# A Mamba layer on one core: order of the skip products, place of the turned norm, engine of the decay steps

### Which function is being tuned?

```python
def _mamba2_block(x, ln_w, ln_b, in_proj_w, conv_w, conv_b, A_log, D, dt_bias, gamma, out_proj_w):
    u = _layernorm(x, ln_w, ln_b)
    zxbcdt = u @ in_proj_w.T                      # z 512, xBC 768, dt 8
    z = zxbcdt[..., :D_INNER]
    xBC = zxbcdt[..., D_INNER:D_INNER + CONV_DIM]
    dt = jax.nn.softplus(zxbcdt[..., -NHEADS:] + dt_bias)
    ...                                           # causal convolution of 4 taps on xBC
    xBC = jax.nn.silu(xc.transpose(0, 2, 1) + conv_b)
    ...                                           # xs (8 heads of 64), Bm, Cm
    dA = jnp.exp(dt * A)
    def step(state, inp):
        state = state * dA_t[:, :, None, None] + (dt_t[:, :, None] * x_t)[..., None] * B_t[:, None, None, :]
        y = jnp.einsum('bhpn,bn->bhp', state, C_t)
        return (state, y)
    ...
    y = ys.transpose(1, 0, 2, 3) + D[None, None, :, None] * xs
    y = y.reshape(Bsz, L, D_INNER) * jax.nn.silu(z)
    y = y * jax.lax.rsqrt(jnp.mean(y * y, -1, keepdims=True) + EPS) * gamma
    return x + y @ out_proj_w.T
```

### What was edited?

The four skip products of a sequence stand in a row, ahead of the wait, with one start of the bank, and the eight heads follow. The turned norm of the next group goes through the columns of the C-B bank that the 100x100 product leaves free, in part 3 of the last sequence of a group, into one of two tiles `u_t`; so VectorE normalizes in part 2, and the banks of the products alternate over groups. The `steps` are made by eight multiplications on ScalarE, behind the exponential of the decay, in place of one operation on GpSimd.

```diff
...
         normed = sb("normed", [L, GROUP, D])
-        u_t = sb("u_t", [P, KD, GL])
+        u_t = [sb(f"u_t{i}", [P, KD, GL]) for i in range(2)]
         acc = sb("acc", [P, 2, GL])
...
 
-        def proj(k):
-            return psum[:, PROJ + k % 2, 0:GL]
+        def proj(g, k):
+            return psum[:, PROJ + (g + k) % 2, 0:GL]
+
+
+        norm_t = psum[:, CB, L:L + GL]
...
                 stage_a(0, 0, part)
+                if part == GROUP - 2:
+                    head(1)
             def pair(g0, last):
...
 
-                if not (type(g) is int and g == 0):
-                    pe.wait_ge(proj_used, g * PRODUCTS - 1 + k)
                 pe.wait_ge(v_norm, g + 1)
+                if g >= 2 and k == 0:
+                    pe.wait_ge(v_cb, (g - 2) * GROUP + GROUP)
+                elif g or k:
+                    pe.wait_ge(act_u, KD * g + k)
                 for b in range(GROUP):
-                    last = pe.transpose(psum[:, PROJ + 1 - k, b * L:(b + 1) * L],
-                                        normed[:, b, k * P:(k + 1) * P], ident[0:L, 0:L])
+                    last = pe.transpose(norm_t[:, b * L:(b + 1) * L], normed[:, b, k * P:(k + 1) * P], ident[0:L, 0:L])
                 last.then_inc(pe_norm_t, 1)
...
                 if part == 0:
-                    pe.wait_ge(act_u, g + 1)
+                    pe.wait_ge(act_u, KD * (g + 1))
                 for k in PARTS[part]:
...
                     call_hooks(hooks, part, k)
-                    if k >= 2:
+                    if part == GROUP - 1 and hooks and g + 1 < GROUPS:
+                        head_half(g + 1, k - PARTS[part][0])
+                    if g * PRODUCTS + k >= 2:
...
                         for d in range(KD):
-                            last = pe.matmul(proj(k), w_in[:, d, cols:cols + P], u_t[:, d, :],
+                            last = pe.matmul(proj(g, k), w_in[:, d, cols:cols + P], u_t[g % 2][:, d, :],
                                              start=d == 0, stop=d == KD - 1)
...
                     pe.matmul(psum[:, Y, c * L:(c + 1) * L], skip[:, c, :], xbc[i][:, c, q * L:(q + 1) * L],
-                              start=True, stop=False)
-                    if c == 0:
-                        pe.wait_ge(p_mix, n + 1)
-                        pe.wait_ge(v_xdt, n + 1)
-                    for h in (2 * c, 2 * c + 1):
-                        half = HEADDIM * (h % 2)
-                        last = pe.matmul(psum[half:half + HEADDIM, Y, c * L:(c + 1) * L], x_dt[j][:, h, :], mix[j][:, h, :],
-                                         start=False, stop=True)
+                              start=c == 0, stop=False)
+                pe.wait_ge(p_mix, n + 1)
+                pe.wait_ge(v_xdt, n + 1)
+                for h in range(HEADS):
+                    half = HEADDIM * (h % 2)
+                    last = pe.matmul(psum[half:half + HEADDIM, Y, (h // 2) * L:(h // 2 + 1) * L],
+                                     x_dt[j][:, h, :], mix[j][:, h, :], start=False, stop=h >= HEADS - 2)
                 last.then_inc(pe_y, 1)
...
                 seq = slice(q * L, (q + 1) * L)
-                head = q == 0 and a_part
-                pe.wait_ge(p_steps, n + 1)
+                pe.wait_ge(act_steps, n + 1)
                 if not first:
...
                 last.then_inc(pe_decay, 1)
-                if head:
-                    head_half(g + 1, 0)
                 pe.wait_ge(v_xbc, g * KC + 2)
...
                     pe.wait_ge(v_cb, n)
+                if q == 0:
+                    pe.wait_ge(act_u, KD * min(g + 2, GROUPS))
                 pe.matmul(psum[0:L, CB, 0:L], xbc[i][:, KX, seq], xbc[i][:, KX + 1, seq],
...
                 last.then_inc(pe_xt, 1)
-                if head:
-                    head_half(g + 1, 1)
                 with_part(a_part, lambda: None if first else out(n - 1, 1 - j), lambda: mix_tokens(n, j))
...
 
+            def head_half(g, k):
+                act.wait_ge(pe_norm_t, KD * g + k + 1)
+                act.activation(u_t[g % 2][:, k, :], norm_t, ACT.Identity, scale=ln_w[:, k:k + 1],
+                               bias=ln_b[:, k:k + 1]).then_inc(act_u, 1)
+
             def stage_a_head(g):
                 for k in range(KD):
-                    act.wait_ge(pe_norm_t, KD * g + k + 1)
-                    last = act.activation(u_t[:, k, :], psum[:, PROJ + 1 - k, 0:GL], ACT.Identity,
-                                          scale=ln_w[:, k:k + 1], bias=ln_b[:, k:k + 1])
-                last.then_inc(act_u, 1)
+                    head_half(g, k)
...
             def stage_a(g, i, part, hooks=()):
+                if part == 3 and g == 0:
+                    make_steps(0, 0, 0)
                 for k in PARTS[part]:
...
                         conv_tanh(g, k - 1)
+                    if part == GROUP - 1 and hooks and g + 1 < GROUPS:
+                        head_half(g + 1, k - PARTS[part][0])
                     call_hooks(hooks, part, k)
...
                     if k and PRODUCT[k - 1][0] == "conv" and k != PARTS[part][-1]:
                         conv_tanh(g, k - 1)
+
+            def make_steps(n, i, q):
+                j = q % 2
+                act.wait_ge(v_dt, n // GROUP + 1)
+                if n >= 2:
+                    act.wait_ge(pe_decay, n - 1)
+                for h in range(HEADS):
+                    last = act.mul(steps[j][:, h, :], upto[:], dt_a[i][:, q, h:h + 1])
+                last.then_inc(act_steps, 1)
...
                                ACT.Exp).then_inc(act_decay, 1)
-                if q == 0 and a_part:
-                    stage_a_head(g + 1)
+                if not final and q < GROUP - 1:
+                    make_steps(n + 1, i, q + 1)
+                if not final and q == GROUP - 1:
+                    make_steps(n + 1, 1 - i, 0)
                 with_part(a_part, lambda: None, lambda: square(n, j))
...
             pool.wait_ge(prep, 1)
-
-            def make_steps(n, i, q):
-
-                j = q % 2
-                if not (type(n) is int and n < 2):
-                    pool.wait_ge(pe_decay, n - 1)
-                pool.tensor_tensor(steps[j][:], bc_mid(upto[:], HEADS), bc_last(dt_a[i][:, q, :], L),
-                                   ALU.mult).then_inc(p_steps, 1)
...
             def stage_a(g, i, part, hooks=()):
-                if part == 3 and type(g) is int and g == 0:
-                    pool.wait_ge(v_dt, 1)
-                    make_steps(0, 0, 0)
                 if part == 1 and not (type(g) is int and g == GROUPS - 1):
...
                 pool.tensor_tensor(mix[j][:], decay[j][:], bc_mid(cb[j][:], HEADS), ALU.mult).then_inc(p_mix, 1)
-                if not final:
-                    if q == GROUP - 1:
-                        pool.wait_ge(v_dt, g + 2)
-                        make_steps(n + 1, 1 - i, 0)
-                    else:
-                        make_steps(n + 1, i, q + 1)
                 if a_part:
...
 
-            pipeline(pool, power, lambda: pool.wait_ge(prep, PREP), stage_a, stage_b, lambda: power_rms(SEQS - 1))
+            pipeline(pool, lambda g: None if g else power(g), lambda: pool.wait_ge(prep, PREP), stage_a, stage_b, lambda: power_rms(SEQS - 1))
...
                     softplus_series(g, i)
-                if part == 3 and more:
+                if part == 2 and more:
                     normalize(g + 1)
...
             def stage_a_head(g):
-                norm_statistics(g)
-                normalize(g)
+                if g == 0:
+                    norm_statistics(g)
+                    normalize(g)
 
...
```

More of the change, by code:

```diff
@@ L160, in mamba_block @@
         v_dt = sem("v_dt")
-        p_steps = sem("p_steps")
+        act_steps = sem("act_steps")
         pe_decay = sem("pe_decay")
@@ L279, in stage_a @@
                             for d in range(KD):
-                                last = pe.matmul(psum[0:L, PROJ + k % 2, b * HEADS:(b + 1) * HEADS],
-                                                 u_t[:, d, b * L:(b + 1) * L], w_in[:, d, 2 * INNER + 2 * STATE:],
+                                last = pe.matmul(proj(g, k)[0:L, b * HEADS:(b + 1) * HEADS],
+                                                 u_t[g % 2][:, d, b * L:(b + 1) * L], w_in[:, d, 2 * INNER + 2 * STATE:],
                                                  start=d == 0, stop=d == KD - 1)
@@ L384, in stage_a @@
                         act.wait_ge(pe_proj, g * PRODUCTS + k + 1)
-                        act.activation(acc[:, e % 2, :], proj(k), ACT.Identity, scale=conv_w[:, c, TAPS - 1:TAPS],
+                        act.activation(acc[:, e % 2, :], proj(g, k), ACT.Identity, scale=conv_w[:, c, TAPS - 1:TAPS],
                                        bias=conv_b[:, c:c + 1]).then_inc(act_tap, 1)
@@ L390, in stage_a @@
                             act.wait_ge(proj_used, g * PRODUCTS + PRODUCT.index(("gate", e - 2)) + 1)
```

(10 more changed lines are left out.)

### Where does the old version spend its time?

One profiled execution on the slowest core, in us unless ns is written; L12 is line 12 of the kernel. 1 busy time (PEld: TensorE's weight loads), 2 busy tenths in 40 slices (PEclk: granted clock), 3 DMA queues, 4 the chain that ended last, 5 costly groups with the idle time before them and its releaser, 6 DMA issues. The chain is left out here.

```text
span 1324.3 us, 27764 instructions
## 1 busy us (share of the span) xinstructions
PE 1198.2 (90%) x9931; PEld 955.2 (72%) x9931; DVE 873.6 (66%) x2750; ACT 520.6 (39%) x946; POOL 453.7 (34%) x384
## 2 busy tenths in 40 slices
PE   5899999999986899999999999999999727999992
PEld 2566666666664588888888888888888526899992
DVE  6788789778854566777777687777767432444441
ACT  2333333333312254445545545554554312344440
POOL 1344444445354120212233223323321622444441
PEclk9899999999998799999999999999999958999997
DMA  4899940000002778777877877687777269444444
GB/s 133 183 209 208 213 99 1 1 0 1 1 1 71 173 196 206 179 177 188 230 199 193 220 186 185 192 227 209 193 198 176 91 225 377 77 79 77 78 65 119
DMA packets 171529, 193.16 MB, mean 146 GB/s; under 512 B 56569, under 2 KB 158918, under 8 KB 171334
## 3 DMA queue, kind: packets, MB, share of 16 engines
q1 hardware_dynamic: 150886, 169.78, 50.6%
q0 software_dynamic: 12304, 14.10, 6.6%
q10 hardware_dynamic: 8208, 7.53, 2.1%
HBM read 126.94 MB, written 94.37 MB: 167 GB/s over the span
## 5 line engine op out<-in xcount | busy, mean ns | idle before, releaser
L1354 DVE CUSTOM_DVE_ANT_0 scored<-psum_c,bias_row 100x362 f32<-100x362 f32 x512 | 263.4, 534 | 88.9 <-PE psum_c L1011 78.4
L1200 ACT ACTIVATE probs<-psum_c 121x800 f32<-121x800 f32 (+1 forms) x192 | 160.9, 838 | 75.0 <-PE psum_c L1036 74.9
L1011 PE MATMUL psum_c<-keys,queries 96*100 96x362 f32 x512 | 177.0, 375 | 8.1 <-DMA queries<-query_turn 6.7
L1032 PE MATMUL psum_c<-queries,keys 96*121 96x256 f32 (+1 forms) x768 | 160.4, 290 | 0.0
L2023 POOL DMA_INDIRECT acc_scratch<-y,x x57 | 88.2, 1547 | 143.4 <-DMA acc_scratch<-y,x 112.5
L286 PE MATMUL psum_m<-u_t,w_in 128*128 128x400 f32 x320 | 129.2, 536 | 8.0 <-DVE acc L525 7.9
L1036 PE MATMUL psum_c<-shift,shift_w 116*121 116x400 f32 (+1 forms) x384 | 133.2, 347 | 0.8 <-DVE shift L1363 0.8
L1032 PEld LDWEIGHTS psum_c<-queries,keys 96*121 96x121 f32 (+1 forms) x768 | 129.7, 184 | 1.7
L1011 PEld LDWEIGHTS psum_c<-keys,queries 96*100 96x100 f32 x512 | 82.8, 167 | 46.6 <-DVE row_max L1354 28.9
L1273 POOL TENSOR_TENSOR ctx_lo<-ctx_raw,ctx_hi 128x724 fp32r<-128x724 f32 x32 | 55.9, 1747 | 170.1 <-ACT ctx_hi L1164 170.1
L1278 POOL TENSOR_TENSOR rstd_c<-var_eps_c,neg_half_c 100x1 f32<-100x1 f32 x32 | 17.9, 558 | 246.3 <-DVE var_eps_c L1320 246.3
(11 more groups left out here) (222 smaller groups left out, 2703.5 us busy)
## 6 DMA issues: line engine op xcount, KB each, us to landing
keys<-key_turn SPq DMA_DIRECT2D x96, 362.0 KB, 5.7
slot_scratch<-in_empty SPq DMA_DIRECT2D x3, 8643.0 KB, 90.9
w_f<-split_scratch SPq DMA_DIRECT2D x8, 2048.0 KB, 17.5
key_turn<-k_hi SPq DMA_DIRECT2D x32, 362.0 KB, 4.7
key_turn<-k_lo SPq DMA_DIRECT2D x32, 362.0 KB, 5.9
ctx_raw<-in_ctx_t SPq DMA_DIRECT2D x32, 361.0 KB, 6.7
queries<-query_turn SPq DMA_DIRECT2D x192, 50.0 KB, 6.0
ws_raw<-in_w SPq DMA_DIRECT2D x16, 512.0 KB, 7.1
```

Source lines behind the costliest of these rows:

```text
L1011: pe.matmul(psum[0:L, KV + (h + 1) % 2, 0:CP], queries[p][:, r, j * L:(j + 1) * L], keys[p][:, r, :], start=True, stop=True).then_inc(pe_m ...
L1032: pe.matmul(out[:, QW * j:QW * (j + 1)], keys[p][:, 2 * g + j, cols], queries[p][:, 2 * g + j, :], start=j == 0, stop=False)
L1200: act.activation(probs[pr][0:rows, c, :].rearrange("p (a b) -> p a b", b=2 * L), score_pairs(psum[0:rows, first:first + 2, :].rearrange("p ...
L1354: dve.tensor_tensor_reduce(out=scored[h % 2][:], in0=psum[0:L, KV + (h + 1) % 2, 0:CP], in1=bias_row[:], scale=1.0, scalar=-3e38, op0=ALU. ...
```

### What were the times without the change?

| | |
|---|---|
| median of 3 runs | 1327.81 us (1321.5 to 1328.13) |
| the profiled execution: time, span | 1326.71 us, 1324.3 us |
| granted TensorE clock, mean of the span | 0.954 of full speed |
| busy from 60 to 360 us (Mamba): PE, DVE, ACT, POOL | 285.5, 254.7, 100.5, 141.7 us |

### What happened to the run time?

Change in run time: -1.6%.

| | before | after |
|---|---|---|
| median | 1324.65 us (4 runs) | 1304.12 us (4 runs, 1303.46 to 1305.04) |
| ratio, 95% interval | | 0.9842 [0.9819, 0.9865] |
| span of the profiled execution | 1324.3 us | 1301.3 us |

The account below looks back on a forecast made before the run. It took TensorE's program order to set the pace in the first stage, VectorE close behind. Gains of 19 + 15 + 8 less 23 us gave 19 us gained, so 1309 us, range 1288 to 1326 us.

Parts of the forecast that it names:

- the mechanism named: First stage, 60 to 360 us: TensorE, about 95% busy in program order, sets the pace; what its order loses counts.
- the sum: Whole kernel: 19 + 15 + 8 - 23 = 19 us gained, giving 1309 us.
- The forecast saving of 0.6 us a sequence: TensorE's skips: four in a row pay about 0.2 us for the weight-shape change once; about 19 us over 32 sequences.
- The waits for the mix and at the head of a group: TensorE: mix wait (5.3 us in 6 groups) shrinks, head waits (4.6 and 3.5 us) go; about 15 us over seven groups.
- Normalizing in part 2: Part with three convolutions: normalization (2.59 us rows, 1.4 residual, some 1.5 back) makes a TensorE wait of 2 to 2.5 us a group.
- wait about 1 us for the reading of the C-B bank: TensorE's turned norm waits about 1 us a group for the reading of C-B.
- About 1.5 us were to come back: VectorE: some 1.5 us return where its small operations no longer collide with the making of steps.
- Eight multiplications on ScalarE, 2.3 us: ScalarE: eight small multiplications a sequence, about 2.3 us, fit into its two thirds of idle time.
- the clock and a shorter last group: Slower clock behind the head's wait may give back a few us; with a shorter last group, 8 us in the sum.
- The slower case: Normalization delays taps 4 us and more, waits drop the clock, ScalarE's steps delay taps elsewhere: 7 us a group, 1337 us; slower 0.11.
- the new waits: TensorE's third-product wait and the turned norm's wait for C-B: 3.3 x 7 = 23 us lost, at most.

### Why was the prediction right, and where it wasn't?

The main cause of the gain: four skip products in a row, and the eight heads (products of `mix` and `x_dt`) behind them, take TensorE 1.80 us a sequence where skips and heads in turn took 2.76. That frees 31 us over 32 sequences. It became 20.5 us of device time (0.9842 [0.9819, 0.9865]) only because the other two parts of the change opened the way. With the skips in a row alone the kernel took 0.9955 of the time before; with the steps on ScalarE added 0.9945, with the turned norm's new place added instead 0.9942; without the skips, and with both others, 1.0026. No run tells the order of the skips from the start flags of the bank, which changed with it (one in place of four).

- The time, 1309 us forecast and 1304.1 measured: right, and by the mechanism named, TensorE's order of work. That the sum came out so near is in part luck, as the end of this section shows.
- The forecast saving of 0.6 us a sequence, as four skips pay once for the change of weight shape, was too small: it is 0.96 us. The skips themselves went from 1.47 us (3 x 0.40 and 0.29) to 0.96, about the 0.5 to 0.6 forecast. The rest came from the heads, 1.29 to 0.84 us, which the prediction left out. With the heads sorted so that neighbours write the same half of the output partitions, they take 1.23 us and the kernel 1311.0 us. A skip ahead of heads takes 0.40 us and one in a row 0.24; that the shape of the weights is the cause was the author's estimate, as no run changed the shape alone. Two passes of heads start 0.007 us apart where they write different halves and 0.086 us apart where they write the same.
- The waits for the mix and at the head of a group were to go, for 15 us: they went, 13.4 us in six groups. But the wait for the mix was to shrink because GpSimd no longer makes the steps, and it fell from 5.3 to 1.3 us with the skips in a row alone, the steps still on GpSimd: four skips stand ahead of it in place of one. And the waits at the head were a term of their own in the sum, while they are the place where the skips' time is lost: with the skips alone the head's wait grew from 1.37 to 2.78 us a group, with the granted clock at 0.50 for 5.8 us behind it.
- Normalizing in part 2, the part with three convolutions, was to make a wait of 2 to 2.5 us for the bank of the third product. It is 2.45 us, but not by the working given, which had VectorE 4.0 - 1.5 = 2.5 us later. From the start of `x_dt` to the taps VectorE takes 206.62 - 200.05 = 6.57 us where it took 215.44 - 210.36 = 5.08, so it is 1.5 us later. The other 1 us is TensorE's own: its block of skips and heads is 0.96 us shorter, so it comes to the wait sooner. With skips and heads in turn again the wait was 1.32 us. Moving half of the normalization on to part 3 cut it to 1.13 us and the kernel to 1298.7, so VectorE's work ahead of the taps makes the rest of the wait.
- The turned norm was to wait about 1 us for the reading of the C-B bank. That was too small: 11.4 / 6 = 1.9 us on average, up to 2.71.
- About 1.5 us were to come back where VectorE's small operations no longer meet GpSimd's making of steps. That was near: the series of small operations in part 2 (the softplus behind the dt product) lost 1.2 us. The normalization lost another 2.6 us, which the prediction did not see: 1.4 on a small operation that had met the mix, and 1.2 on the normed rows. Its place in part 2 was enough for both: with the steps back on GpSimd and the normalization left in part 2 it stayed short (with the steps on ScalarE and the normalization in part 3, only the normed rows were), while the series took 3.83 us again, the wait for the third product's bank was 4.50 us and the kernel took 1317.0.
- Eight multiplications on ScalarE, 2.3 us, were to fit into its idle time: they take 2.25 us, and they fit where the turned norm has left the head of the group. Where it hasn't, they stand ahead of it and hold TensorE for 2.84 us, and the kernel took 1317.55.
- Eight us were to come from the clock and a shorter last group. The clock gave nothing back: its mean over the span was 0.954 before and is 0.953. The last group is 9.1 us shorter, but it has eight sequences behind its dt products, and 8 x 0.96 = 7.7 us of this are the skips' saving, which the sum has already.
- The slower case, 7 us a group lost, was put at 1337 us. Its own terms give 7 x 7 = 49 us against 42 gained, or 1335. It had each wait drop the clock, and not each did: in the changed kernel the granted clock was 1.00 from 208.6 to 218.0 us, behind the waits of 2.45 us (until 208.62) and 2.71 us (until 214.89).

The weakest step is the sum. It has no term for what one part is worth without the others: the skips alone, with 19 us in the sum, gained 0.45%, about 6 us. And its total held because errors nearly cancelled: the skips gave 31 us in place of 19, the new waits took 26.1 / 6 x 7 = 30 in place of 23, and clock and last group gave about 1.4 beside the skips in place of 8.

Where the gain lies in time in the two profiled executions, by the starts of the groups' dt products (the first of a group's 11) and of the last output projection: 2.1 us up to the third dt products (94.09 against 91.95), 11.0 in the five groups that follow (234.22 against 223.23), and the last group 9.1 (77.58 against 68.45). In the last 4 sequences there are no products beside the scan, so none of the new waits, and one takes about 6.3 us in place of 7.3 to 7.8.

### What carries over to other kernels?

When an engine's own work is shortened, ask at which wait the next engine will catch it, and price the parts together: here one part gave 0.45%, with one of two others 0.55% and 0.58%, the two others without it nothing, and all three 1.6%. Try matmuls of one tile shape in a row (here four skips took 0.96 us so, and 1.47 between heads), with neighbours that write different halves of the output partitions (here 16 passes took 0.84 us, and 1.23 sorted by halves). Read the median and the maximum of a small operation: the one of 100x4 elements that took 1.53 us here was waiting for another engine. Look which of that engine's operations it meets before moving one: here it was the mix, so taking the steps off GpSimd left it at 1.53 us, and moving the small operation to another part brought it to 0.16.

### What did the runs show of the hardware?

- Sixteen passes of heads (weights 100x64, 100 columns) took 0.84 us with neighbours in different halves of the output partitions, and 1.23 us in the same half. Passes of different halves started 0.007 us apart, those of the same half 0.086 us. Four skips between heads took 1.47 us, in a row 0.96.
- A stretch of TensorE at a lower clock (granted clock 0.50) cost nothing where a wait behind it had room: in the changed kernel a wait for C-B was 1.02 us behind a decay product at 2.87 us (122.20 us) and 2.71 us behind one at 1.51 us (210.07 us), and from one group's dt products to the next it was 44.0 us in both. In the group from 224.06 us the lower clock came behind that wait (granted clock 0.56 from 259 to 266 us), and the group took 47.1 us.
